# Output transposed by DMA and Wo's product moved to the end of the step, in a gated slot attention layer with its feed-forward

**Profile.** The page is one execution under the profiler, slowest core; times in us unless marked ns, Lnnn a source line. Parts: engine busy times, 40 slices in busy tenths (PEclk is TensorE's granted clock), DMA queues, the critical chain, the costliest instruction groups (busy, mean ns, idle before and its releaser), DMA issues.

```text
span 1526.0 us, 25321 instructions; the slowest of 8 cores (1517.5 to 1526.0 us)
## 1 busy us (share of the span) xinstructions
PE 1482.5 (97%) x8240; PEld 713.5 (47%) x8240; DVE 691.4 (45%) x1357; ACT 565.0 (37%) x1095; POOL 519.2 (34%) x817
## 2 busy tenths in 40 slices
PE   5999998999999999999999999999999999999997
PEld 2454554555555554444444444444444444444443
DVE  0155443444454446662562552543642642733632
ACT  1565555555655555630230330320320421411310
POOL 2056665665666666642202202103102102003012
PEclk9999999999999999999999999999999999999998
DMA  9936769655757578797003013022021031031001
GB/s 151 150 78 122 127 123 124 153 112 129 131 120 140 113 128 144 159 234 231 27 6 120 15 36 103 0 68 71 1 70 69 1 84 55 1 97 70 15 28 56
DMA packets 105549, 139.63 MB, mean 92 GB/s; under 512 B 72878, under 2 KB 77004, under 8 KB 103500
## 3 DMA queue, kind: packets, MB, share of 16 engines
q1 hardware_dynamic: 92748, 95.54, 24.7%
q0 software_dynamic: 12672, 42.47, 17.1%
HBM read 114.89 MB, written 50.36 MB: 108 GB/s over the span
## 4 chain that ended last, share of the span: by engine, by line
PE 88%; DVE 3%; DMA 3%; issue 2%; POOL 1%; SPq 1%; ACT 1%; DVEq 0%; POOLq 0%; ACTq 0%
PE ps L497 28%; PE ps L678 26%; PE ps L472 12%; PE ps L517 7%; PE ps L488 5%; PE ps L662 2%; DMA xc<-xt 2%; PE ps L480 1%; PE ps L455 1%; DVE otm L735 1%; PE ps L624 1%; PE ps L670 1%; SPq L273 1%; PE ps L502 1%; PE ps L540 1%
## 5 line engine op out<-in xcount | busy, mean ns | idle before, releaser
L497 PE MATMUL ps<-x1t,w 128*128 128x512 bf16 x2048 | 446.1, 379 | 1.5 <-DVE uu L720 1.4
L497 PEld LDWEIGHTS ps<-x1t,w 128*128 128x128 bf16 x2048 | 199.5, 98 | 240.9 <-issue 2.8
L917 ACT ACTIVATE sn<-ps,fwork 128x512 bf16<-128x512 f32 x256 | 175.8, 687 | 250.8 <-PE ps L497 236.7
L720 DVE SCALAR_TENSOR_TENSOR uu<-sn,fwork,ps 128x512 bf16<-128x512 bf16 x256 | 190.9, 746 | 121.3 <-ACT sn L917 121.3
L435 POOL TENSOR_TENSOR small<-small 128x1 f32<-128x1 f32 x31 | 6.0, 193 | 645.1 <-DVE yp L841 645.1
L678 PE MATMUL ps<-w,acl 128*128 128x512 bf16 x928 | 205.0, 379 | 0.0
L678 PE MATMUL ps<-w,ach 128*128 128x512 bf16 x928 | 205.0, 379 | 0.0
L1021 ACT ACTIVATE junky<-yp 128x1024 bf16<-128x1024 f32 x31 | 32.8, 1057 | 406.3 <-DVE yp L841 393.4
L841 DVE SCALAR_TENSOR_TENSOR yp<-ps,xr 128x512 f32<-128x512 f32 x64 | 41.7, 689 | 257.1 <-PE ps L678 229.1
L678 PEld LDWEIGHTS ps<-w,ach 128*128 128x128 bf16 x928 | 90.9, 98 | 109.4
L678 PEld LDWEIGHTS ps<-w,acl 128*128 128x128 bf16 x928 | 90.8, 98 | 109.5
(11 more groups left out here) (130 smaller groups left out, 1578.1 us busy)
## 6 DMA issues: line engine op xcount, KB each, us to landing
xres<-x SPq DMA_DIRECT2D x32, 512.0 KB, 8.8
x1f_scr<-x1f SPq DMA_DIRECT2D x32, 512.0 KB, 3.8
xr<-x1f_scr SPq DMA_DIRECT2D x32, 512.0 KB, 3.4
y<-yp SPq DMA_DIRECT2D x31, 512.0 KB, 3.3
xc<-xt POOLq DMA_DIRECT2D x8, 1024.0 KB, 9.7
x1b_scr<-x1f POOLq DMA_DIRECT2D x32, 256.0 KB, 6.7
w2b_scr<-w POOLq DMA_DIRECT2D x16, 512.0 KB, 9.2
w<-w POOLq DMA_DIRECT2D x16, 512.0 KB, 13.0
```

What stands on the lines that cost most here:

```text
L497: k = mm(out[:], w1[f // 8][:, f % 8, dc, :], x1t[:, dc, :], start=dc == 0, stop=dc == 7)
L720: v.scalar_tensor_tensor(uu[m % 2][:], sn[m % 2][:], CC[:, f:f + 1], ps[bank[n]][:], ALU.mult, ALU.add).then_inc(S["dv_u"], 1)
L917: act(sn[m % 2][:], src[:], AF.Sin, scale=0.1, bias=BS[:, f:f + 1]).then_inc(S["ac_fill"], 1)
```

**Old kernel.**

| | before |
|---|---|
| median of 3 runs (lowest, highest) | 1536.5 us (1532.92, 1564.3) |
| profiled execution, its own time / span of its slowest core | 1527.64 us / 1526.0 us |
| busy in the span: TensorE / VectorE / ScalarE / GpSimd | 97% / 45% / 37% / 34% |
| TensorE busy from 0 to 50 us, 50 to 95, 95 to 150 | 32.6, 43.9, 51.1 us |
| TensorE busy from 150 to 250 us, 250 to 350, 350 to 450, 450 to 550 | 100.0, 95.1, 99.6, 100.0 us |
| TensorE busy from 550 to 600 us, 600 to 650, 650 to 700 | 49.4, 46.4, 49.3 us |
| ScalarE and GpSimd busy from 450 to 550 us | 59.7, 66.9 us |
| DMA share of 16 engines from 450 to 550 us, over the span | 60%, 42% |
| GpSimd's norm of x1 (L362), one | 3.80 us |
| ScalarE's pass over 128x1024 (L939), one | 1.05 us |
| mean granted TensorE clock of the 8 cores | 0.996 to 0.998 |

**Task.**

```python
q = _swish((x @ Wq).reshape(b, t, H, K))          # H = 4, K = V = 256, M = 64
k = _swish((x @ Wk).reshape(b, t, H, K))
v = (x @ Wv).reshape(b, t, H, V)
f = jax.nn.log_sigmoid((x @ Wf).reshape(b, t, H, M)) / 8.0
s = 1.0 - jnp.exp(f)
# for each token:
#   hk = hk * exp(f) + k (outer) s ; p = softmax(q * scale @ hk)
#   hv = hv * exp(f) + s (outer) v ; o = p @ hv
o = o * jax.lax.rsqrt(jnp.mean(o * o, axis=-1, keepdims=True) + NORM_EPS) * g_norm_w
x1 = _layernorm(x + o.reshape(b, t, H * V) @ Wo)
h = x1 @ W1 + b1                                   # 1024 -> 4096
a = relu(h + (cos(th) * wr + sin(th) * wi) * wi * sin(th + 0.1 * h) * 0.1)
y = _layernorm(x1 + a @ W2 + b2)
```

**Patch.** The normalised output of step u - 1 is transposed by a DMA from SBUF to SBUF, asked for by the SyncE queue as soon as VectorE has written it, and Wo's product of step u - 1 stands at the end of step u. The residual of step u - 2 is made in step u, and so is its layer norm, which ScalarE applies (an Identity with scale and bias). Keys are transposed by DMA from step 2 on. GpSimd makes the scaled states before the gates. The last six chunks of x are loaded in four pieces, asked for ahead of the layer norm's small operations. The transposes of x1's first 512 tokens are made in four parts. The order of the products, the PSUM banks of some and the waits go with it.

```diff
# SyncE
-                e.wait_ge(S["pe_D"], updates_before(u - 3))
+                if u >= 4:
+                    e.wait_ge(S["pe_D"], updates_before(u - 3))
                 e.dma_start(out=ktm[u % 4][:], in_=kf[u // 4 % 2][:, u % 4].rearrange("p f t -> p (f t)"),
                             transpose=True).then_inc(S["d_kT%d" % (u % 4)], 16)
+            def out_transpose(u):
...
+                e.wait_ge(S["dv_on"], 4 * u + 4)
+                if u >= 1:
+                    e.wait_ge(S["pe_A"], u)
+                e.dma_start(out=ofm[:], in_=otm[:].rearrange("p r h f -> p (r h f)"), transpose=True
+                            ).then_inc(S["d_oT"], 16)
...
+            def store_x1(u):
+                e.wait_ge(S["ac_x1f"], u + 1)
+                e.dma_start(out=x1f_h.ap()[u * 128:(u + 1) * 128, :], in_=x1f[:]).then_inc(S["d_sxf"], 16)
...
-                if KD <= u + 2 < NU and has_update(u + 2):
-                    key_transpose(u + 2)
+                if u >= 1:
+                    out_transpose(u - 1)
                 if u >= 2:
                     e.wait_ge(S["dv_res"], 2 * (u - 1))
                 e.dma_start(out=xres[u % 2][:], in_=x_h.ap()[u * 128:(u + 1) * 128, :]
                             ).then_inc(S["d_xres%d" % (u % 2)], 16)
+                if 2 <= u < NU - 2 and has_update(u + 2):
+                    key_transpose(u + 2)
                 if u + 1 < NU and has_update(u + 1):
                     decay(u + 1)
-                if u >= 1:
-                    e.wait_ge(S["po_x1f"], u)
-                    e.dma_start(out=x1f_h.ap()[(u - 1) * 128:u * 128, :], in_=x1f[:]).then_inc(S["d_sxf"], 16)
-                if u == 8:
-                    e.wait_ge(S["d_sxb"], 16 * 4)
-                    e.dma_start(out=x1t[:], in_=x1b_h.ap()[0:512, :], transpose=True).then_inc(S["d_x1t"], 16)
...
+                if u < 2:
+                    key_transpose(u + 2)
...
+                if u >= 2:
+                    store_x1(u - 2)
+                if 5 <= u < 9:
+                    i = u - 5
+                    e.wait_ge(S["d_sxb"], 16 * (i + 1))
+                    e.dma_start(out=x1t[:, :, i * 128:(i + 1) * 128], in_=x1b_h.ap()[i * 128:(i + 1) * 128, :],
+                                transpose=True).then_inc(S["d_x1t"], 16)
+            out_transpose(NU - 1)
+            store_x1(NU - 2)
# GpSimd
         def _(e):
-            def load_x(c):
-                e.dma_start(out=xc[c % 2][:], in_=xt_h.ap()[c]).then_inc(S["d_x%d" % (c % 2)], 16)
-            load_x(0)
+            def load_x(c, first, last, n):
+                step = (last - first) // n
+                for dc in range(first, last, step):
+                    e.dma_start(out=xc[c % 2][:, dc:dc + step], in_=xt_h.ap()[c, :, dc:dc + step]
+                                ).then_inc(S["d_x%d" % (c % 2)], 16)
+            load_x(0, 0, 8, 1)
...
+            load_x(1, 0, 8, 1)
...
+            for i in range(8):
+                e.dma_start(out=wo[:, i], in_=wo_h.ap()[:, i]).then_inc(S["d_wo"], 16)
...
-                if u >= 1:
-                    e.wait_ge(S["d_sxf"], 16 * u)
-                    e.wait_ge(S["d_sxb"], 16 * u)
-                e.tensor_scalar(x1f[:], x1p[:], sml[:, 41:42], sml[:, 45:46], ALU.subtract, ALU.mult
-                                ).then_inc(S["po_x1f"], 1)
-                e.wait_ge(S["po_x1f"], u + 1)
+                e.tensor_scalar(sml[:, 46:47], sml[:, 41:42], sml[:, 45:46], -1.0, ALU.mult, ALU.mult
+                                ).then_inc(S["po_nm"], 1)
...
+            def store_x1b(u):
+                e.wait_ge(S["ac_x1f"], u + 1)
                 e.dma_start(out=x1b_h.ap()[u * 128:(u + 1) * 128, :], in_=x1f[:]).then_inc(S["d_sxb"], 16)
...
-                e.wait_ge(S["dv_Z"], u + 1)
-                e.tensor_tensor(sml[:, 36:40], sml[:, 4:8], sml[:, 4:8], ALU.mult).then_inc(S["po_zz"], 1)
-                e.wait_ge(S["po_zz"], 2 * u + 1)
-                e.tensor_scalar(sml[:, 8:12], sml[:, 36:40], 256.0 * EPS, 0.0, ALU.mult, ALU.add).then_inc(S["po_zz"], 1)
-                if u + 1 < NU:
-                    gate_P(u + 1)
...
                                     .broadcast_to([128, 4, 2, 64]), ALU.mult).then_inc(S["po_hkc"], 1)
                     e.wait_ge(S["po_hkc"], n + 1)
                     e.tensor_copy(hkb[:], hkc[:].rearrange("p h a m -> p (h a) m")).then_inc(S["po_hkb"], 1)
+                    e.wait_ge(S["dv_hv"], n + 1)
+                    e.wait_ge(S["d_ebc%d" % (u % 2)], 16 * eb_uses[u])
+                    e.tensor_tensor(hvb[(u + 1) % 2][:], hvt[:], ebc[u % 2][:].rearrange("p (r a) -> p r a", a=1)
+                                    .broadcast_to([128, 2, 256]), ALU.mult).then_inc(S["po_hvb"], 1)
+                e.wait_ge(S["dv_Z"], u + 1)
+                e.tensor_tensor(sml[:, 36:40], sml[:, 4:8], sml[:, 4:8], ALU.mult).then_inc(S["po_zz"], 1)
+                e.wait_ge(S["po_zz"], 2 * u + 1)
+                e.tensor_scalar(sml[:, 8:12], sml[:, 36:40], 256.0 * EPS, 0.0, ALU.mult, ALU.add).then_inc(S["po_zz"], 1)
+                if u % 4 == 2 and u // 4 + 2 < NC:
+                    e.wait_ge(S["pe_fill"], idx[("v", u + 1, 1)] + 1)
+                    load_x(u // 4 + 2, 0, 8, 4)
+                if u >= 2:
+                    x1_stats(u - 2)
+                    x1_norm(u - 2)
+                if u + 1 < NU:
+                    gate_P(u + 1)
                 e.wait_ge(S["po_zz"], 2 * u + 2)
                 e.wait_ge(S["ac_osq"], 4 * u + 4)
                     e.wait_ge(S["dv_on"], 4 * u)
                 e.tensor_tensor(sml[:, 20:24], sml[:, 16:20], NHALF.broadcast_to([128, 4]), ALU.pow
                                 ).then_inc(S["po_r"], 1)
-                if u % 4 == 2 and u // 4 + 2 < NC:
-                    e.wait_ge(S["pe_fill"], idx[("v", u + 1, 1)] + 1)
-                    load_x(u // 4 + 2)
-                if has_update(u):
-                    n = updates_before(u)
-                    e.wait_ge(S["dv_hv"], n + 1)
-                    e.wait_ge(S["d_ebc%d" % (u % 2)], 16 * eb_uses[u])
-                    e.tensor_tensor(hvb[(u + 1) % 2][:], hvt[:], ebc[u % 2][:].rearrange("p (r a) -> p r a", a=1)
-                                    .broadcast_to([128, 2, 256]), ALU.mult).then_inc(S["po_hvb"], 1)
-                if u >= 1:
# TensorE
-            def out_transpose(u):
-                e.wait_ge(S["dv_on"], 4 * u + 4)
-                for i in range(8):
-                    k = tr(psb[2][:, i * 128:(i + 1) * 128], otm[:, i // 4, i // 2 % 2, (i % 2) * 128:(i % 2) * 128 + 128],
-                           i == 0, i == 7)
-                k.then_inc(S["pe_oT"], 1)
             def out_product(u):
-                e.wait_ge(S["dv_oTe"], u + 1)
+                e.wait_ge(S["d_oT"], 16 * (u + 1))
...
+                product(m[0])
+                if u + 1 == NU:
+                    e.wait_ge(S["dv_res"], 2 * (u - 1))
+                product(m[1])
                 if has_update(u):
                     if u < KD:
                         e.wait_ge(S["dv_kt"], u + 1)
                     else:
                         e.wait_ge(S["d_kT%d" % (u % 4)], 16 * kt_uses[u])
-                        e.wait_ge(S["dv_res"], 2 * (u - 1))
...
+                    if u >= 2:
+                        e.wait_ge(S["dv_res"], 2 * (u - 1))
...
-                product(m[0])
-                product(m[1])
-                if u >= 1:
-                    out_transpose(u - 1)
-                if f[1] is not None:
+                if u >= 4:
                     product(f[1])
+                if u + 1 < NU:
+                    if u >= 1:
+                        e.wait_ge(S["dv_on"], 4 * u)
+                    gates(u + 1)
...
-                if u >= 1:
-                    if has_update(u):
-                        e.wait_ge(S["dv_hv"], updates_before(u) + 1)
-                    out_product(u - 1)
-                if u + 1 < NU:
-                    gates(u + 1)
+                product(f[1] if u < 4 else f[2])
...
-                product(f[2])
+                product(f[2] if u < 4 else f[3])
...
-                if f[3] is not None:
-                    product(f[3])
                 if m[2] is not None:
                     product(m[2])
-            for f in range(18, 22):
+                if u >= 1:
+                    if has_update(u):
+                        e.wait_ge(S["dv_hkT"], updates_before(u) + 1)
+                        e.wait_ge(S["dv_hv"], updates_before(u) + 1)
+                    elif u + 1 < NU:
+                        e.wait_ge(S["dv_res"], 2 * (u - 1))
+                    else:
+                        e.wait_ge(S["dv_u"], w1_no(0, 13) + 1)
+                    out_product(u - 1)
+            for f in range(18, 26):
                 product(("w1", 0, f))
-            out_transpose(NU - 1)
-            for f in range(22, 25):
-                product(("w1", 0, f))
+            e.wait_ge(S["dv_res"], 2 * (NU - 1))
```

(161 more changed lines are left out.)

5 lines of the change are left out of this document (1 added, 4 removed), and 2 rows, old and new, of the table sems.

**Forecast.** TensorE was taken to bound the 32 steps: 1536.5 us less 20.7 of transposes, less 5 of state wait and first steps, plus 6 for late DMA transposes gives 1517; stated as 1515 us, range 1498 to 1538.

**Effect.** The edit saved 0.79% of the run time.

| | before | after |
|---|---|---|
| median of 9 runs (lowest) | 1532.67 us (1527.12) | 1518.94 us (1516.09) |
| ratio of after to before | | 0.9921, 95% interval 0.9897 to 0.9946 |
| profiled execution, its own time / span of its slowest core | 1527.64 / 1526.0 us | 1516.09 / 1514.5 us |
| TensorE / VectorE / ScalarE / GpSimd busy | 1482.5 / 691.4 / 565.0 / 519.2 us | 1467.1 / 660.1 / 595.9 / 415.0 us |
| DMA share of 16 engines, 450 to 550 us | 60% | 81% |

The kernel is 0.8% faster, some 12 us (0.0079 x 1532.67). The medians above hold a few executions in which the cores of one die ran longer at a lower clock; the ratio leaves them out, so it says less than the difference of the medians.

A forecast was written before the change was run, and what follows sets the result against it.

The forecast's parts named there:

- the forecast's own terms: Whole kernel: 1536.5 us before, less 20.7 of transposes, less 5 of waits and first steps, plus 6 for late transposes: 1517.
- 0.61 us a step for the output's transposes: The 32 steps: eight output transposes leaving TensorE save 0.61 us a step, 19.5 us in all.
- The charge for late transposes: Wo's product at each step's end: output DMA transposes mostly in time, 5 to 7 us charged in all.
- The wait for the scaled state: TensorE's 4.5 us waiting for hkb: 3 us come back because GpSimd makes the state before other work.
- The first steps: Start of the 32 steps: the reordered first steps give 2 us, key transposes removed 2 x 0.6 us.
- The other side: The 32 steps: DMA transposes under load mostly take 10 us and more, 64 us of waits, 1575 us; slower: 0.10.

**Why the prediction was right, and where it was off.**

The forecast was 1515 us, 1498 to 1538, most likely within 2%; the time was 1518.94 us and the ratio 0.9921. The direction and the range held, and so did "within 2%". The gain was 12 us where the forecast's own terms gave 20. That 1515 came so near is in part luck: it starts from 1536.5 us for the kernel before, and the median of nine was 1532.67, so that 4 us of the start stand against 8 us of the gain.

**The main cause of the gain: 0.5 us of transposes a step left an engine that was always busy.** The forecast held that TensorE is the bound in the 32 steps and that whatever leaves it comes off the end. With the output's transposes put back on TensorE and the rest of the change kept, the steps grew from 18.00 to 18.51 us, 24 of them from 431.3 to 443.2 us, and the kernel from 1518.29 to 1525.66 us, 7.4 of the 12 us. The trace shows no price for it in these steps of the slowest core: the DMA share rose from 60 to 81% (450 to 550 us), and the median output transpose landed in 4.2 us. Its place in the step came as forecast: in the step that starts at 360.37 us it is asked for at 366.41, 6.0 us in (6.3 by the forecast), and Wo's product starts at 374.92, 14.6 us in (14.3). That is 8.5 us for a transfer of 4.2.

**The term that was mis-sized: 0.61 us a step for the output's transposes.** The forecast took the busy time of eight transposes. That counts from the start of the first matmul to the end of the last, and the last one's end lies inside the next product's time. In the timeline of TensorE in the kernel before, the next product starts 0.45 us behind their start:

```profile
289.77 0.61 PE L455 MATMUL ps<-idb_s,otm 128*128 128x128 bf16 x8
290.22 1.89 PE L488 MATMUL ps<-wv_s,xc 128*128 128x512 bf16 x8
```

By the run with the transposes back on TensorE it was 0.50, which is 16 us over 32 steps, not 19.5. The Trainium skill, "TensorE: Matmul & The Clock Gate", section "Step-by-step: what each phase is for", says that the drain of one matmul overlaps the fill of the next, so that a stream is spaced by its columns alone; the trace agrees, with 219 ns for one transpose and 0.45 us for eight.

**The charge for late transposes, 5 to 7 us in all, was too low, and its reason did not hold.** The forecast expected the output's transpose mostly in time, because it is asked for ahead of the big loads. In steps 4 to 27 it was in time on the slowest core. In the last steps W1's loads are asked for 5.6 and 6.9 us ahead of it, and it is itself asked for later, 7.95 and 9.2 us into the step instead of 6.04, since VectorE has W1's activation to do first. That cost 11.5 us: waits of 2.7 and 5.9 us, and 1.5 and 1.4 us because the granted clock, 1.00 in the kernel before from 550 to 650 us, fell to 0.97 and 0.93 in the two halves of that stretch: a mean of 2.4 GHz and of short times at 1.2 GHz behind the waits. The loads decide it: with W1's last ten loads asked for half a step later, TensorE waited at most 0.23 us for the output in the last four steps, and the three of them before the last took 57.0 to 57.1 us on every core, against 59.1 to 61.6. With the loads half a step to a step earlier, and on another chip, the stretch from the last step's start to the end took 889 to 891 us, against 892 to 895. A part of the loss there is not the output's: with its transposes back on TensorE that stretch still took 888.9 to 893.7 us, 887.0 in the kernel before.

The steps in the middle are not safe either. When the changed kernel ran again, TensorE waited up to 2.1 us by core for the output's transpose in steps 4 to 27; in the two kernels with W1's loads earlier, whose edits do not touch these steps, it waited up to 5.0 us. Why the transfer is late there stays open.

The Trainium skill, "DMA: Bandwidth & Descriptors", section "Issuing engines are not separate DMA queues", says that transfers issued by different engines interleave on the same 16 DMA engines. The trace agrees: SyncE's transpose took 10.5 and 11.2 us behind GpSimd's loads, and 4.2 us in the median.

**The wait for the scaled state, 3 us, was more, and its cause another.** The forecast gave it to GpSimd's new order. In the trace of before, SyncE's queue stands 12.85 us on one transpose of x1 and 5.01 us on the next, the decay row is late, and this one wait cost the slowest core 6.4 us (451.9 against 445.5 us). With only the transpose of x1 split in four, the long step was gone on all cores. In the kernel before that alone gave a ratio of 0.9989 (0.9972 to 1.0006), since cores then lost as much on a late decay row in W1's steps. The profiled execution of the changed kernel has no such wait. Whether the split or the new order keeps it out was not tried apart, and neither does so always: in the two kernels with W1's loads earlier, which have both, GpSimd waited up to 12.0 us for that row in steps 5 to 11.

**The first steps gave less than forecast.** The forecast took 5 us out of steps 0 to 3: three times 0.61 us of output transposes, 1.2 us of key transposes, and 2 us for the new order. With all three they got 1.2 to 2.5 us shorter (from 61.8 to between 59.3 and 60.6 us), and with the output's transposes back on TensorE 0.9 to 1.9 us. So the new order was worth little there.

**The other side, each step waiting 2 us for a transpose of 10 us and more, did not come.** Such transposes exist, in the last steps beside W1's loads (10.5 and 11.2 us) and in some executions in steps 4 to 27 (up to 11.2 us), but the median was 4.2 us.

On the slowest cores: 1.3 us later at the first step, -2.0 in steps 0 to 3, -20.6 in steps 4 to 27 (of which -11.9 the output's transposes, -6.4 the long step, -2.3 the rest of the change), +2.5 in steps 28 to 30, +7.4 behind them: -11.4 us, 1526.0 to 1514.5 us.

**What to carry to other kernels.**

Work moved from a saturated engine to DMA pays its spacing on that engine, the distance between starts and not the busy time, as long as the transfer has slack in the stage where it runs. Look then at the stage where the DMA engines carry bulk loads: the small transfers that the bound engine needs become its waits there, and moving the loads by half a step takes away one wait and can make a longer one at the next small transfer (13.2 us for 5.9 here). On 8 cores the slowest counts, so a rare late transfer on some cores hides what a change brings on all.

**What the runs showed of the hardware.**

- One DMA transpose of 512 x 1024 elements held SyncE's queue for 12.85 us before the next issue (8.8 to 14.2 us on the 8 cores); the seven later ones of that size took 5.95 to 6.11 us. Split in parts of 128 tokens, each part took 1.5 us in the median and at most 4.0 us over all runs; a key transpose of the same size as a part up to 10.1 us.
- Waits of 2.7 and 5.9 us on TensorE cost 1.5 and 1.4 us more behind them: 16 matmuls of 128x512 took 5.17 and 5.00 us instead of 3.62. It does not follow every wait of that length: behind one of 3.33 us, in the kernel with the transposes back on TensorE, 16 took 3.61 us, as they did behind one of 1.35 us.
- A store of 256 KB took 18.8 us behind four 512 KB loads of its own queue and beside a 2 MB load of the other; the median of such stores was 4.1 us in the same kernel.
